# Perceiver block on one core: weights split a group ahead inside the projection loop, x loaded further ahead, keys transposed in another bank

## Chip, core and metric

One NeuronCore of one Trainium2 chip. The metric is device time of one execution in microseconds (us); lower is better. The five compute engines (TensorE or PE, VectorE or DVE, ScalarE or ACT, GpSimd or POOL, and SyncE or SP, which issues most transfers) each run their own instructions in order and wait for one another by semaphores. PEld is TensorE's weight load, which overlaps its matmuls.

## What is computed

x is 64 batches of 64 tokens of 512 numbers, float32. Three steps each add to x:

```python
x = x + cross_attention(layernorm(x), ctx)   # 32 heads of 16, 8 kv heads, 128 context rows, mask, softmax
x = x + ssm(layernorm(x))                    # below
x = x + moe(layernorm(x))                    # softmax over 64 experts, top 8, weights @ expert_bias
# ssm: proj = x @ in_proj_w.T -> gate (4096), x/B/C channels (4096 + 1024 + 1024), dt (64)
#   causal 4-tap conv and silu on x/B/C; dt = softplus(dt + bias); state decays by exp(dt * A), 64 heads, 8 groups
#   y = C.state + D*x; y = y * silu(gate) scaled by its group's rms; out = (y * norm_weight) @ out_proj_w.T
```

The kernel's attention normalizes with layernorm inside each pair; the two large weight matrices are used as float16 pairs (high part and low part of a scaled weight), so each is split once: a sum of squares gives a bound, a power of two from it is the scale, then high = f16(w*scale) and low = w*scale - high. The pieces go to DRAM and are read back where they are used.

## The kernel before

The work runs in four stages, one after the other; in each, every engine has its order written out by hand, with semaphores (`Signal.at(turn, n)`) between them.

**Pair stage** (`a_turns`, 32 turns, one pair of batches, 128 rows, each). A turn has two halves of the heads. Half by half: `pe_scores` (PE) fills banks 0 to 3; `dve_mask` (L344) brings them to `prob`; `dve_softmax` takes the row minimum (L356) and subtracts it on DVE for half the heads (L360), `pool_subtract` (L366) on POOL for the others; `act_exp` (L373); `pe_values` transposes the probabilities (L391) through banks 4 and 5, from which `act_copy_probs` (L438) copies, and weighs the values (L407); `act_outT` (L421), `pe_back` (L428), and `dve_out`: reciprocal (L448), product (L450), and the sum onto x (L456). For the pair two ahead, `norm_pair` (DVE L261 to L266), `pool_rstd` (L279) and `apply_norm` (DVE L273) make the normed x; `pe_front_x`, `act_front_x`, `pe_front_k`, `act_front_k` turn it and the keys (x in bank 6, keys in bank 4); `pool_values` (L286) brings the values over. In every turn a thirty-second of the input weights is also split: `act_w_square` (L204), `pe_w_total`, `dve_w_scale` (L219 to L229), `act_w_high` (L234, L237), `pool_w_low` (L242), loaded and stored by SP.

DVE's order in a turn i is: mask(i, half 1), out(i-1, half 1), norm_pair(i+2), softmax(i, half 1), apply_norm(i+2), w_scale, mask(i+1, half 0), out(i, half 0), softmax(i+1, half 0).

**Token stage** (`b_turns`, 8 tiles of 512 tokens): layernorm again (L524 to L540), transposes, the f16 pair of the normed x stored to DRAM (`xt`), dt by softplus (ACT L682 to L688, DVE) and the decays (L694) stored to DRAM. Each turn also splits an eighth of the output weights: POOL multiplies by the norm weight (L585), ACT squares (L594), PE sums, DVE scales, ACT (L624) and DVE (L629) make the two parts.

**Group loop** (`c_pe_turn`, `c_act_turn`, `c_dve_turn`, `c_pool_turn`: 8 groups of 8 tiles, 64 turns): ten projections of 12 matmuls (L801), conv (ACT L926, DVE L1040), silu (L931), gates, the scan (DVE L1053) and the head products (L816), the gated square and its sums (ACT L903 and L908, POOL L1099 and L1101, PE L831 `norm_sums`), and the output products (L841). `turn_x` (L863) is PE's transpose of the conv's result. SP loads the next group's weights during a group's last turn.

**Expert stage** (`d_turns`): the last step, 8 tiles.

## Time and profile before

| | us |
|---|---|
| median of 3 runs | 3705.02 (3698.08 to 3713.47) |
| the profiled execution | 3699.33, its span 3697.7 |
| busy in the span: PE, DVE, ACT, POOL | 3280.5, 2905.7, 1826.9, 717.1 |
| mean granted TensorE clock | 0.948 |

The span runs from the first to the last instruction of the profiled execution, the time has 1.6 us more. Busy shares are means over four stages that differ, so they are to be read by stage: the pair stage lasts to about 640 us, the token stage from 654 to 836, the group loop to about 3540, the expert stage to the end.

### The profile page before, as it was taken

The page shows a single profiled execution, that of the slowest core. Times are in us where ns is not written, and L with a number is a line of the kernel's source. Part 1 is how long each engine was busy: PE and PEld are TensorE (multiplying, and loading weights), DVE is VectorE, ACT ScalarE, POOL GpSimd, SP SyncE. Part 2 cuts the span into 40 slices and gives each one's busy share as a digit, 9 for nine tenths or more (in the row PEclk, how much of TensorE's full clock was granted, in tenths as well). Part 3 has the DMA queues.
Part 4 walks back from the last instruction along what each step waited for, and adds up shares of the span by engine and source line. Part 5 has one row for each costly group of instructions (what it writes and reads, how often), then busy time and mean ns, then how long its engine had stood idle before and what let it go on. Part 6 is the DMA issues. An engine that isn't in the chain of part 4 may idle for free. (4 is left out here: it accounts for less than half of the span.)

```text
span 3697.7 us, 77996 instructions
## 1 busy us (share of the span) xinstructions
PE 3280.5 (89%) x28026; PEld 1798.1 (49%) x28026; DVE 2905.7 (79%) x4296; ACT 1826.9 (49%) x2491; POOL 717.1 (19%) x435
## 2 busy tenths in 40 slices
PE   5666666339999999999999999999999999999965
PEld 4444454224555555555555555555555555555533
DVE  8999997657777777777777777777777777777778
ACT  5777777444444444444444444444444444444433
POOL 3444454331111111111111111111111111111123
PEclk9888888669999999999999999999999999999987
DMA  2222222442112221211221132122212112211102
GB/s 80 83 88 87 95 88 71 181 166 70 45 45 76 66 57 45 85 46 56 85 57 45 45 85 68 45 50 80 55 58 75 57 45 54 82 63 45 34 12 80
DMA packets 86179, 254.28 MB, mean 69 GB/s; under 512 B 11520, under 2 KB 20352, under 8 KB 72832
## 3 DMA queue, kind: packets, MB, share of 16 engines
q1 hardware_dynamic: 84992, 245.45, 21.9%
q0 software_dynamic: 1152, 8.39, 0.6%
q8 instruction: 19, 0.31, 0.0%
q14 instruction: 16, 0.13, 0.0%
HBM read 206.63 MB, written 47.19 MB: 69 GB/s over the span
## 5 line engine op out<-in xcount | busy, mean ns | idle before, releaser
L801 PE MATMUL bank<-work 128*128 128x512 f16 x7680 | 1713.3, 379 | 0.0
L801 PEld LDWEIGHTS bank<-work 128*128 128x128 f16 x7680 | 736.4, 98 | 860.7 <-issue 2.4
L1040 DVE SCALAR_TENSOR_TENSOR work<-bank,cw,work 128x488 f32<-128x488 f32 (+2 forms) x1152 | 842.4, 731 | 282.3 <-ACT work L926 211.9
L841 PE MATMUL bank<-work 128*128 128x512 f16 x3120 | 707.0, 380 | 2.6 <-DVE acc L1023 2.6
L926 ACT ACTIVATE work<-bank,cb,cw 128x512 f32<-128x512 f32 x384 | 297.4, 775 | 746.2 <-PE bank L801 742.1
L931 ACT ACTIVATE work<-work 128x512 f32<-128x512 f32 x384 | 242.0, 630 | 732.2 <-DVE work L1040 732.2
L1099 POOL TENSOR_TENSOR work<-work 128x1024 f32<-128x1024 f32 x65 | 153.2, 2357 | 2047.4 <-ACT work L908 2047.4
L841 PEld LDWEIGHTS bank<-work 128*128 128x128 f16 x3120 | 305.7, 98 | 329.1 <-issue 5.9
L1023 DVE SCALAR_TENSOR_TENSOR acc<-bank,work,acc 128x512 f32 x260 | 194.0, 747 | 215.3 <-PE bank L841 215.1
L1053 DVE TENSOR_TENSOR_SCAN work<-work,eye 128x512 f32<-128x512 f32 x256 | 304.1, 1209 | 0.0
L391 PE MATMUL bank<-ident,work 128*128 128x128 f32 x1024 | 178.7, 332 | 134.5 <-ACT work L373 105.6
L1046 DVE TENSOR_TENSOR work<-bank,dt_tok 128x512 f32<-128x512 f32 x256 | 174.9, 683 | 95.8 <-PE bank L863 95.8
L391 PEld LDWEIGHTS bank<-ident,work 128*128 128x128 f32 x1024 | 145.0, 171 | 161.5 <-issue 106.7
L366 POOL TENSOR_TENSOR work<-work,small 128x1024 f32<-128x1024 f32 x64 | 187.8, 2934 | 100.8 <-DVE small L356 100.8
L979 DVE TENSOR_TENSOR work<-work,bank 128x512 f32<-128x512 f32 x260 | 166.4, 683 | 34.5 <-PE bank L816 34.5
L947 ACT ACTIVATE work<-work,dsk 128x512 f32<-128x512 f32 x256 | 182.9, 714 | 10.4 <-ACT work L931 6.4
L939 ACT ACTIVATE work<-bank,w_unscale 128x512 f32<-128x512 f32 x256 | 172.7, 675 | 1.6
L438 ACT ACTIVATE work<-bank 128x512 f32<-128x512 f32 x256 | 142.9, 593 | 54.1 <-PE bank L391 53.9
L816 PEld LDWEIGHTS bank<-work 64*64 64x64 f32 x8320 | 134.0, 135 | 73.2 <-issue 73.1
L816 PE MATMUL bank<-work 64*64 64x64 f32 x8320 | 151.8, 222 | 18.8 <-POOLq L1498 18.8
L1061 DVE TENSOR_TENSOR work<-work,bank 128x512 f32<-128x512 f32 x256 | 167.3, 679 | 0.0
L344 DVE SCALAR_TENSOR_TENSOR work<-bank,work 128x512 f32<-128x512 f32 x256 | 158.5, 681 | 10.3 <-PE bank L333 10.3
(148 smaller groups left out, 3518.2 us busy)
## 6 DMA issues: line engine op xcount, KB each, us to landing
work<-xt SPq DMA_DIRECT2D x64, 1024.0 KB, 4.8
work<-da SPq DMA_DIRECT2D x128, 512.0 KB, 6.9
work<-in_w_in SPq DMA_DIRECT2D x16, 768.0 KB, 4.3
w_split<-work SPq DMA_DIRECT2D x16, 768.0 KB, 3.3
work<-w_split SPq DMA_DIRECT2D x24, 512.0 KB, 3.6
acc<-in_x SPq DMA_DIRECT2D x32, 256.0 KB, 3.9
work<-in_w_in SPq DMA_DIRECT2D x16, 512.0 KB, 3.6
w_split<-work SPq DMA_DIRECT2D x16, 512.0 KB, 2.7
```

The costliest lines, as they stand in the source:

```text
L366: pool.tensor_tensor(heads, heads, low[:, half, 8:16].unsqueeze(2).broadcast_to([P, 8, T_CTX]), ALU.subtract) \
L391: mm = pe.transpose(bank[4 + m % 2][:, h * P:(h + 1) * P], prob[:, half, m, h * T_CTX:(h + 1) * T_CTX], ident[:, :])
L801: mm = pe.matmul(b[:, :], w_g[:, n, w_part, k, :], xT[:, par, x_part, k, :], start=s == 0, stop=s == len(steps) - 1)
L816: mm = pe.matmul(bank[4 + 2 * half + b][64 * (h % 2):64 * (h % 2) + 64, (h // 2) * P + q2 * SEQ:(h // 2) * P + (q2 + 1) * SEQ], dtx[64 * b ...
L841: mm = pe.matmul(bank[6 + q % 2][:, :], yn[:, y_part, t, q * P:(q + 1) * P], w_o[:, w_part, t, :], start=s == 0, stop=s == len(steps) - 1)
L926: act.activation(cv[:, n % 3, :], bank[PLACE[n] % 3][:, :], ACT.Identity, bias=cb[:, bass.ds(i, 1)], scale=cw[:, bass.ds(i, 1), 3]).then_i ...
L931: act.activation(bc[:, n, :] if n < 2 else xs[:, n - 2, :], cv[:, n % 3, :], ACT.Silu) \
L947: act.activation(y[:, t, :], xs[:, t, :], ACT.Copy, scale=dsk[:, bass.ds(g * 4 + t, 1)]).then_inc(c_xd.sem, 1)
L1023: dve.scalar_tensor_tensor(out=a, in0=bank[6 + q % 2][:, :], scalar=rs[:, q:q + 1], in1=a, op0=ALU.mult, op1=ALU.add).then_inc(c_acc.sem, 1)
L1040: dve.scalar_tensor_tensor(out=o[:, :, s:], in0=h[:, :, 0:SEQ - s], scalar=cw[:, bass.ds(i, 1), tap], in1=o[:, :, s:], op0=ALU.mult, op1=A ...
L1046: dve.tensor_tensor(dtx[:, :, t * P:(t + 1) * P].rearrange("p q (h c) -> p q h c", c=HP), bank[4 + t % 2][:, :].rearrange("p (q h c) -> p ...
L1053: dve.tensor_tensor_scan(mm_sb[:, q, :], da[:, q, :], eye[:, :], 0.0, ALU.mult, ALU.add) \
```

## The change

- The input and output weights come as one array `w_all` of 896 columns a unit (640 of the input weights, 256 of the output weights), 8 units a group. Group 0 is squared in 8 turns of the pair stage (turns 2 to 9) and split in 8 others (10 to 17). Group 1 is squared in the 8 turns of the token stage. In the group loop, turn `it` splits a unit of the next group (`act_scale`, `act_high`, `pool_low`) and squares one of the group after it (`act_square`); a group's scale is made when the next group begins (`pe_total`, `dve_bound`). The arrays are padded, so the last groups split and square units that nobody reads.
- In the pair stage the normed x is made by ACT (`act_norm`, after two more small POOL operations) instead of by DVE, and the sum onto x by POOL (`pool_residual`) instead of by DVE.
- The keys are transposed in bank 6, after the normed x has been copied out of it, in the middle of the first half's probabilities, on PE and on ACT.
- SP loads x two pairs further ahead and the context apart from it. The small weights of the token stage are loaded at the start, the group loop's first weights before the pair stage ends, and those of the expert stage after the group loop.
- In the token stage the norm weight, the squares, scales and parts of the output weights are gone; `b_dve_stats` runs one tile further ahead, POOL clears `gs` there, and the first transfers of the group loop are issued in the last turn.

The core of the diff; lines of the spare semaphore `stand` are left out without a mark:

```diff
+        def load_square(sp, u, first=False):
+            if not first:
+                sp.wait_ge(q_sq.sem, q_sq.at(u - 1, 2))
...
+        def load_split(sp, u, first=False):
+            if not first:
+                sp.wait_ge(p_lo.sem, p_lo.at(u - 1, 1))
...
+        def store_split(sp, u):
+            sp.wait_ge(p_lo.sem, p_lo.at(u, 1))
...
+            sp.dma_start(wo_d[:, :, bass.ds(u * O_UNIT, O_UNIT)], p_half[:, :, W_UNIT:UNIT]).then_inc(p_st.sem, 16)
+        def act_square(act, u, col, t, group):
+            act.wait_ge(q_in.sem, q_in.at(u, 16))
+            if not (isinstance(group, int) and group == 0):
+                act.wait_ge(w_tot.sem, w_tot.at(group - 1, 1))
...
+        def pe_total(pe, group, into, by):
+            pe.wait_ge(q_sq.sem, q_sq.at(group * TILES + TILES - 1, 2))
+            pe.matmul(into, by, sums[:, :], start=True, stop=True).then_inc(w_tot.sem, 1)
+        def dve_bound(dve, group, total, first=False):
+            dve.wait_ge(w_tot.sem, w_tot.at(group, 1))
+            if not first:
+                dve.wait_ge(p_sc.sem, p_sc.at(group * TILES - 1, 2))
...
+            dve.tensor_reduce(bound[:, 0:2], total.rearrange("p (m u) -> p m u", m=2), AX_X, ALU.add).then_inc(w_sc.sem, 1)
+            dve.wait_ge(w_sc.sem, w_sc.at(group, 1))
...
+            dve.tensor_scalar(bound[:, 2:4].bitcast(U32), bound[:, 0:2].bitcast(U32), 1, EXPONENT,
+                              ALU.logical_shift_right, ALU.bitwise_and).then_inc(w_sc.sem, 1)
+            dve.wait_ge(w_sc.sem, w_sc.at(group, 2))
...
+        def act_scale(act, u, t, group):
+            act.wait_ge(p_in.sem, p_in.at(u, 16))
+            act.wait_ge(w_sc.sem, w_sc.at(group, 7))
...
+            act.activation(p_buf[:, 0:W_UNIT], p_buf[:, 0:W_UNIT], ACT.Copy, scale=bound[:, 6:7]).then_inc(p_sc.sem, 1)
+            act.activation(p_buf[:, W_UNIT:UNIT], p_buf[:, W_UNIT:UNIT], ACT.Copy, scale=one(o_fac, t)).then_inc(p_sc.sem, 1)
+        def act_high(act, u, first=False):
+            act.wait_ge(p_sc.sem, p_sc.at(u, 2))
+            if not first:
+                act.wait_ge(p_st.sem, p_st.at(u - 1, 32))
...
+        def pool_low(pool, u):
+            pool.wait_ge(p_hi.sem, p_hi.at(u, 1))
...
+        def load_x(sp, i, first=False):
             if not first:
                 sp.wait_ge(a_x.sem, a_x.at(i - 1, 16))
             sp.dma_start(acc_pair(i), x_v[i]).then_inc(a_x.sem, 16)
...
+        def load_ctx(sp, i, par, first=False):
+            if not first:
                 sp.wait_ge(a_front.sem, a_front.at(i - 2, 2))
                 sp.wait_ge(a_v.sem, a_v.at(i - 2, 1))
...
-        def apply_norm(dve, i, first=False):
-            dve.wait_ge(a_rstd.sem, a_rstd.at(i, 1))
-            if not first:
-                dve.wait_ge(a_front.sem, a_front.at(i - 1, 1))
-            dve.tensor_scalar(xh.rearrange("p (r g d) -> p r g d", r=REPS, d=HD),
-                              acc_pair(i).rearrange("p (g r d) -> p r g d", r=REPS, d=HD), mv[:, 0:1], rstd,
-                              ALU.subtract, ALU.mult).then_inc(a_xh.sem, 1)
...
+        def act_norm(act, i, first=False):
+            act.wait_ge(a_rstd.sem, a_rstd.at(i, 3))
+            if not first:
+                act.wait_ge(a_front.sem, a_front.at(i - 1, 1))
+            act.activation(xh.rearrange("p (r g d) -> p r g d", r=REPS, d=HD),
+                           acc_pair(i).rearrange("p (g r d) -> p r g d", r=REPS, d=HD), ACT.Identity,
+                           scale=rstd, bias=shift[:, 1:2]).then_inc(a_xh.sem, 1)
...
-                mm = pe.transpose(bank[4][:, b * T_CTX:(b + 1) * T_CTX], ctx_sb[:, par, b, :], ident[:, :])
+                mm = pe.transpose(bank[6][:, b * T_CTX:(b + 1) * T_CTX], ctx_sb[:, par, b, :], ident[:, :])
...
+            if middle is not None:
+                middle()
             turn_probs(2)
...
+                if m == 2 and middle is not None:
+                    middle()
                 act.wait_ge(a_pt.sem, a_pt.at(i, 4 * half + m + 1))
...
+        def pool_residual(pool, i, half):
+            pool.wait_ge(a_out.sem, a_out.at(i, 2 * half + 2))
+            if half == 0:
+                pool.wait_ge(a_xh.sem, a_xh.at(i, 1))
             x_half = acc_pair(i).rearrange("p (g r d) -> p r g d", r=REPS, d=HD)[:, 2 * half:2 * half + 2]
-            if half == 0:
-                dve.wait_ge(a_xh.sem, a_xh.at(i, 1))
-            dve.tensor_tensor(x_half, x_half, att.rearrange("p (r g d) -> p r g d", r=2, d=HD), ALU.add) \
-                .then_inc(a_out.sem, 1)
...
+        def a_turns(engine, turn, between=None):
             turn(0, 0, 0, first=True)
             turn(1, 0, 1)
-            with engine.Fori(1, PAIRS // 2 - 1) as r:
-                turn(2 * r, r, 0)
-                turn(2 * r + 1, r, 1)
+            with engine.Fori(SQUARES, SPLITS) as r:
+                for par in range(2):
+                    turn(2 * r + par, r, par, square=(r - SQUARES) * 2 + par, tile=r - SQUARES)
+            if between is not None:
+                between()
+            with engine.Fori(SPLITS, SPLITS + 4) as r:
+                for par in range(2):
+                    turn(2 * r + par, r, par, split=(r - SPLITS) * 2 + par, tile=r - SPLITS)
+            with engine.Fori(SPLITS + 4, PAIRS // 2 - 1) as r:
+                for par in range(2):
+                    turn(2 * r + par, r, par)
...
+        def c_pe_group(pe, g):
+            pe.wait_ge(c_m.sem, c_m.at(g * TILES - 1, 4))
+            pe_total(pe, g + 1, bank[3][:, 256:256 + 2 * TILES], ones)
+        def c_dve_group(dve, g):
+            dve.wait_ge(w_tap.sem, w_tap.at(g, 1))
+            dve_bound(dve, g + 1, bank[3][:, 256:256 + 2 * TILES])
+        def c_act_group(act, g):
+            act.wait_ge(w_tap.sem, w_tap.at(g, 1))
...
             tap(0)
             silu(0)
             gate(0)
+            act_scale(act, it + TILES, j, g + 1)
             tap(1)
             square_gated(act, it, 1 - par)
             gate(1)
+            act_high(act, it + TILES)
             silu(1)
             square(act, it)
             tap(2)
...
             skip(3)
+            act_square(act, it + 2 * TILES, j * 2 + par, j, g + 2)
...
+        def c_pool_turn(pool, it, last=False):
+            if not last:
+                pool_low(pool, it + TILES)
             pool.wait_ge(c_sq.sem, c_sq.at(it, 1))
...
                 projected(sp, it, 3)
                 load_weights(sp, g + 1, 2, 4, c_wxa)
+                store_split(sp, it + TILES)
+                load_split(sp, it + TILES + 1)
                 projected(sp, it, CT + GATES - 1)
+                sp.wait_ge(p_st.sem, p_st.at(it + TILES, 32))
...
+            if not (final and not last):
+                store_split(sp, it + TILES)
+                load_split(sp, it + TILES + 1)
...
+            load_square(sp, it + 2 * TILES + 1)
...
+                load_x(sp, i)
+            for i in range(2, 4):
+                load_ctx(sp, i, i % 2)
+            with sp.Fori(SQUARES + 1, SPLITS + 1) as r:
+                for par in range(2):
+                    load_x(sp, 2 * r + par + 2)
+                    load_ctx(sp, 2 * r + par, par)
+                    load_square(sp, (r - SQUARES - 1) * 2 + par + 1)
+            with sp.Fori(SPLITS + 1, SPLITS + 5) as r:
+                for par in range(2):
+                    load_x(sp, 2 * r + par + 2)
+                    load_ctx(sp, 2 * r + par, par)
+                    store_split(sp, (r - SPLITS - 1) * 2 + par)
+                    load_split(sp, (r - SPLITS - 1) * 2 + par + 1)
+            with sp.Fori(SPLITS + 5, PAIRS // 2 - 1) as r:
+                for par in range(2):
+                    load_x(sp, 2 * r + par + 2)
+                    load_ctx(sp, 2 * r + par, par)
...
+                if not first:
+                    pool_residual(pool, i - 1, 1)
                 if not late:
                     pool_rstd(pool, i + 2)
                 pool_subtract(pool, i, 1)
                 if not late:
                     pool_values(pool, i + 2, par, r + 1)
+                pool_residual(pool, i, 0)
                 if not last:
                     pool_subtract(pool, i + 1, 0)
-                if not first:
-                    pool_w_low(pool, i - 1, 1 - par)
+                if split is not None:
+                    pool_low(pool, split)
...
+            pool.memset(gs, 0.0).then_inc(c_gate.sem, 4)
             pool.memset(mm_sb, 0.0).then_inc(c_m.sem, 4)
             pool.memset(dtx, 0.0).then_inc(c_dtx.sem, 4)
+            pool_taps(pool, 0)
...
                 if not last:
                     act_front_x(act, i + 1)
-                act_copy_probs(act, i, 0, first)
+                act_copy_probs(act, i, 0, first, middle=None if last else lambda: act_front_k(act, i + 1))
                 act_outT(act, i, 0)
-                if not last:
-                    act_front_k(act, i + 1)
                 act_exp(act, i, 1)
+                if not late:
+                    act_norm(act, i + 2)
                 act_copy_probs(act, i, 1)
                 act_outT(act, i, 1)
-                if not first:
-                    act_w_high(act, i - 1, 1 - par)
-                act_w_square(act, i, r, par, first)
                 if not last:
                     act_exp(act, i + 1, 0)
+                if square is not None:
+                    act_square(act, square, square, tile, 0)
+                if split is not None:
+                    act_scale(act, split, tile, 0)
+                    act_high(act, split, first=False)
...
+                act_square(act, TILES + u, u, r - par, 1)
...
                     norm_pair(dve, i + 2)
                 dve_softmax(dve, i, 1)
-                if not late:
-                    apply_norm(dve, i + 2)
-                if not first:
-                    dve_w_scale(dve, i - 1, r - 1 + par, 1 - par, isinstance(i, int) and i == 1)
...
                     pe_front_x(pe, i + 1)
-                pe_values(pe, i, 0, par, first)
-                if not first:
-                    pe_w_total(pe, i - 1, i if last else i + 1)
+                pe_values(pe, i, 0, par, first,
+                          middle=None if last else lambda: pe_front_k(pe, i + 1, 1 - par, r + par))
                 if not last:
-                    pe_front_k(pe, i + 1, 1 - par, r + par)
                     pe_scores(pe, i + 1, 0)
```

`dve_bound` goes on with the scale of both matrices, its reciprocal and the four factors `o_fac` (eight small operations in all). The lambda of DVE's `a_turns` and a `between` of PE make group 0's scale between turns 9 and 10.

## Rows read from the trace of the kernel before

**Rows 1.** Windows: span and length, busy us (count) per engine, TensorE clock, DMA.

```profile
300.00:500.00 200.00, 135.61 (x1812) 99.27 (x1812) 186.68 (x270) 149.57 (x218) 96.07 (x51) 0.85 0.26 91
...
700.00:760.00 60.00, 25.57 (x95) 16.29 (x94) 37.90 (x75) 31.18 (x46) 18.23 (x9) 0.67 0.44 164
...
1000.00:2000.00 1000.00, 1000.00 (x8056) 517.05 (x8055) 774.58 (x1092) 451.19 (x592) 113.17 (x78) 1.00 0.21 60
```

**Rows 2.** Groups by form, 100 to 600 us: busy, mean ns, idle before.

```profile
L366 POOL TENSOR_TENSOR work<-work,small 128x1024 f32<-128x1024 f32 x51 | 149.7, 2934 | 67.0 <-DVE small L356 67.0
...
L273 DVE TENSOR_SCALAR work<-acc,small 128x512 f32 x26 | 55.1, 2120 | 0.0
...
L456 DVE TENSOR_TENSOR acc<-acc,work 128x256 f32 x52 | 48.6, 934 | 9.5 <-DVE work L450 7.6
...
L229 DVE RECIPROCAL work<-work 128x1 f32<-128x1 f32 x26 | 4.0, 155 | 0.0
```

**Rows 3.** Timeline, two pair turns: start, length, instruction, [idle before <-releaser].

```profile
299.09 1.22 DVE L360 TENSOR_TENSOR work<-work,small 128x1024 f32<-128x1024 f32 x1
...
304.46 1.09 ACT L438 ACTIVATE work<-bank 128x512 f32<-128x512 f32 x2 [0.26 <-PE bank L391]
...
306.41 1.08 PE L407 MATMUL bank<-work 128*32 128x128 f32 x32 [1.50 <-DVE work L450]
...
307.68 0.40 POOL L286 COPY work<-work 128x256 f32<-128x256 f32 x1 [5.61 <-PE bank L407]
...
310.27 2.48 DVE L344 SCALAR_TENSOR_TENSOR work<-bank,work 128x512 f32<-128x512 f32 x4
...
317.87 1.23 DVE L360 TENSOR_TENSOR work<-work,small 128x1024 f32<-128x1024 f32 x1
...
330.81 3.10 POOL L242 TENSOR_TENSOR work<-work 128x1536 f16<-128x1536 f32 x1
...
332.28 1.92 DVE L456 TENSOR_TENSOR acc<-acc,work 128x256 f32 x1 [0.17 <-DVE work L450]
```

**Rows 4.** Groups, 700 to 760 us (three tiles of the token stage).

```profile
L629 DVE SCALAR_TENSOR_TENSOR work<-work 128x2048 f16<-128x2048 f32 x3 | 7.1, 2351 | 2.9 <-ACT work L624 2.9
L624 ACT ACTIVATE work<-work 128x2048 f16<-128x2048 f32 x3 | 6.2, 2063 | 0.0
L594 ACT ACTIVATE work<-work 128x2048 bf16<-128x2048 f32 x3 | 5.7, 1909 | 16.6 <-POOL work L585 16.6
```

**Rows 5.** Timeline, 636 to 837 us: pairs' end, token stage, first group.

```profile
636.89 0.66 PE L428 MATMUL bank<-ident,work 128*128 128x128 f32 x4 [0.72 <-ACT work L421]
...
646.08 1.28 ACT L1539 ACT_TABLE_LOAD   x1
...
654.41 2.47 DVE L524 BATCH_NORM_STATS2 work<-acc 128x6 f32<-128x512 f32 x4 [9.72 <-DMA work<-in_a_log]
...
669.30 6.42 DVE L532 TENSOR_SCALAR work<-work 128x4 f32<-128x4 f32 x1
...
673.88 1.81 POOL L1471 MEMSET work<- 128x2048 f32 x1
...
674.23 0.67 ACT L682 ACTIVATE work<-bank,work 64x512 f32<-64x512 f32 x1
...
813.25 0.67 ACT L682 ACTIVATE work<-bank,work 64x512 f32<-64x512 f32 x1
...
836.16 1.99 PE L816 MATMUL bank<-work 64*64 64x64 f32 x64 [18.81 <-POOLq L1498]
```

**Rows 6.** Timeline of one turn of the group loop, 1021 to 1041 us.

```profile
1021.94 2.33 DVE L1053 TENSOR_TENSOR_SCAN work<-work,eye 128x512 f32<-128x512 f32 x2
...
1024.56 2.36 POOL L1099 TENSOR_TENSOR work<-work 128x1024 f32<-128x1024 f32 x1 [35.21 <-ACT work L908]
...
1029.01 0.97 PEld L831 LDWEIGHTS bank<-work 128*128 128x128 f32 x8
...
1040.86 0.42 PEld L863 LDWEIGHTS bank<-ident,work 128*128 128x128 f32 x4 [0.47 <-ACT work L931]
```

More of the change, by code:

```diff
@@ L183, in w_tiles @@
-        def w_tiles(r, par):
-            return bass.ds(r * sum(W_TURN) + par * W_TURN[0], W_TURN[par])
-        def load_w(sp, r, par, first=False):
+        a_out = signal("a_out", 4)
+        a_res = signal("a_res", 2)
+        q_in = signal("q_in", 16)
+        q_sq = signal("q_sq", 2)
+        w_tot = signal("w_tot", 1)
+        w_sc = signal("w_sc", 7)
+        w_tap = signal("w_tap", 1)
+        p_in = signal("p_in", 16)
+        p_sc = signal("p_sc", 2)
+        p_hi = signal("p_hi", 1)
@@ L373, in act_exp, with pe_values @@
                 act.activation(heads, heads, ACT.Exp, scale=-1.0).then_inc(a_exp.sem, 1)
-        def pe_values(pe, i, half, par, first=False, last=False):
+        def pe_values(pe, i, half, par, first=False, middle=None):
             def turn_probs(m):
@@ L1390, in _ @@
                 sp.dma_start(dst, src).then_inc(consts_in, 16)
-            load_pair(sp, 0, 0, first=True)
-            load_pair(sp, 1, 1, second=True)
-            load_w(sp, 0, 0, first=True)
-            load_w(sp, 0, 1, first=True)
-            load_pair(sp, 2, 0)
-            load_pair(sp, 3, 1)
-            with sp.Fori(2, PAIRS // 2) as r:
-                for par in range(2):
-                    load_pair(sp, 2 * r + par, par)
-                    store_w(sp, r - 2, par)
-                    load_w(sp, r - 1, par)
@@ L1451, in _, with turn @@
             pool_subtract(pool, 0, 0)
-            def turn(i, r, par, first=False, late=False, last=False):
+            def turn(i, r, par, first=False, late=False, last=False, square=None, split=None, tile=None):
+                if not first:
+                    pool_residual(pool, i - 1, 1)
                 if not late:
@@ L1588, in _, with turn @@
             dve_softmax(dve, 0, 0)
-            apply_norm(dve, 1)
-            def turn(i, r, par, first=False, late=False, last=False):
+            def turn(i, r, par, first=False, late=False, last=False, square=None, split=None, tile=None):
                 dve_mask(dve, i, 1, first)
                 if not first:
-                    dve_out(dve, i - 1, 1)
+                    dve_out(dve, i - 1, 1, isinstance(i, int) and i == 1)
                 if not late:
@@ L1619, in b_turn @@
                 if not last:
-                    b_dve_stats(dve, u + 1)
+                    b_dve_norm(dve, u + 1)
                 b_dve_dt(dve, u, first)
-                if not last:
-                    b_dve_norm(dve, u + 1)
-                dve_wo_scale(dve, u, first)
+                if not (last or late_turn(u)):
+                    b_dve_stats(dve, u + 2)
                 if not last:
@@ L1674, in _, with turn @@
             pe_scores(pe, 0, 0, first=True)
-            def turn(i, r, par, first=False, late=False, last=False):
+            def turn(i, r, par, first=False, late=False, last=False, square=None, split=None, tile=None):
                 pe_scores(pe, i, 1)
@@ L1698, in b_turn @@
             def b_turn(u, r, par, first=False, last=False):
-                b_pe_tok(pe, u, first)
-                pe_wo_total(pe, u, first)
                 if not last:
                     b_pe_x(pe, u + 1)
+                b_pe_tok(pe, u, first)
+                if not last:
                     b_pe_dt(pe, u + 1)
```

388 lines of the change are left out of this document (163 added, 225 removed).

## The prediction

> **What bounds the kernel now.** I read the windows first, since the four stages have different limits. In the pair stage DVE is busy 186.7 of 200 us while PE has 136, ACT 150 and POOL 96; in the token stage no engine is busy for more than two thirds of the window; in the group loop PE is busy for all of 1000 us at a granted clock of 1.00, and DVE has a quarter to spare [rows 1]. So three questions follow: what leaves DVE in the pair stage, which chain of waits sets a tile in the token stage, and whether the work that moves into the group loop stays off PE's path there.
>
> A pair turn is 19.23 us (26 of L273 in 500 us), of which DVE works 17.95 (186.7/200 of it). L273 takes 2.12 us for 512 numbers a partition, and L456 0.93 on average for 256 [rows 2]. The reader is to see that neither is its own work: one L456 starts 1.47 us after POOL's L242, lasts 1.92, and ends just after L242 does [rows 3]. DVE is held there by what POOL is doing. In the token stage L532, four numbers a partition, lasts 6.42 us until POOL's second memset ends at 675.69, so a hold can outlast one POOL instruction [rows 5].
>
> In the token stage a tile takes 19.86 us (674.23 to 813.25 is seven). Each begins with ACT's L594 waiting 5.5 us for POOL's product with the norm weight; the softplus of the tile is queued behind it on ACT [rows 4, 5].
>
> **The pair stage, part by part.** DVE loses L273 (2.12), two of L456 (1.87) and the four scale operations (0.62, by L229's 0.155): 17.95 - 4.61 = 13.3. It kept 1.28 us of small waits a turn; with these its floor is 14.6 us [rows 1, 2]. That is one bound. The other comes from two loops of waits that DVE's work used to cover.
>
> *Loop 1, second half.* Count from S, DVE's subtraction for half 1 (299.09). The last copy of probabilities ends at 305.55, S + 6.46; half of the weighing (0.54) and the next scores (32 small matmuls as in the weighing, 1.1) bring S + 8.1 [rows 3]. `act_norm` now sits between the exponentials and those copies; it has no row, the nearest is a 512-number ACT pass, half of L438's 1.09 and a little, 0.6. So the mask of the next half 1 may begin at S + 8.7. From that mask to the next S took 7.60 (310.27 to 317.87), less the 1.0 that L456 had in it: 6.6 [rows 3]. Sum 15.3; the wait at PE ends last by little.
>
> *Loop 2, first half, through POOL.* `pool_values` waits for the last weighing, S + 7.7, and takes 0.40; behind it now stands `pool_residual`, for which I take 0.7 (a quarter of L366's 2.93 for a quarter of its size; bounds 0.5 and 1.5); only then the subtraction of the next half 0, which so starts at about S + 8.9, 2 us after its data [rows 2, 3]. Its end is at S + 11.9. From the end of POOL's subtraction to the end of scores took 8.1 - 3.0 = 5.1 in loop 1; here ACT also has the copy of the normed x and two of the keys in between, three short passes of about 0.5 each: scores end at S + 18.5. DVE then needs mask, out, reduction and subtraction, 14.6 - 6.6 - 1.2 = 6.8, and after the next mask the 6.6: S + 31.9 for two turns, **16.0 us a turn**. I add 0.5 for holds of DVE's subtraction beside POOL's residual and for PE's clock, 0.85 in this stage, and take 16.5; the ends are 14.6 (DVE's floor) and 17.5.
>
> The squares (8 turns) put two ACT passes ahead of the copies in loop 2: 896 numbers at L594's 1.91 for 2048 are 0.8, with the fixed part of two passes and two accumulator reads about 1.7, half of it per turn: 17.35. The splits (8 turns) put 2.3 us on ACT (three passes), then `pool_low`, 896 of L242's 1536 numbers in 3.10, 1.8; behind it on POOL wait the residual, three small operations and the next subtraction [rows 3, 4]. Round that whole loop I count 19.5, as much as a turn before; ends 17.5 and 20.5. SP's store waits for `pool_low` with the next loads of x behind it; x is then still four turns ahead, which costs nothing.
>
> Sum: 15 x 16.5 + 8 x 17.35 + 8 x 19.5 = 542, with 4 for the scale between turns 9 and 10 and a later start, against 31 x 19.23 = 596: **-50**.
>
> **Between the stages.** PE ends the last pair at 637.55 and DVE could add it to x by 638.3, but the token stage starts at 654.41, behind the last split and small loads issued after it [rows 5]. Both are gone from there: **-16**.
>
> **The token stage.** DVE's 37.9 of 60 us [rows 1] are 12.5 a tile; less L629 (2.35) and four small operations (0.6) it is 9.6, and with waits 9.9. ACT loses L594 and L624 (4.0 of 10.3) and gains the squares (1.7), so 8.0, PE has 8.5: DVE sets the tile [rows 1, 4]. The stage took 181.8 from 654.41 to 836.16. Now: 13 until the first softplus (it was 19.8, with 5.5 of wait and 1.9 of L594 in it), 7 x 9.9 = 69, and 12 after the last (22.9 before, with L624, L629, the store of the output weights and a clearing of 4096 numbers, two L1471, in it). POOL now clears 8192 numbers a partition early in this stage, four times L1471's 1.81; the layernorm of tile 1 has operations of the kind that L532 shows held, so I add 5 (bounds 0 and 7) [rows 5]. Sum 99: **-82**.
>
> **The group loop.** Each turn gets 896 numbers of squares, of scaling and of the high part on ACT (4 us, against 55% idle), `pool_low` on POOL, three transfers on SP's queue, and once a group a small matmul and eight small DVE operations, before which DVE is idle anyway. What is late can be seen from two rows: PE already waits 0.47 for ACT at `turn_x` (L863) in this turn, so DVE has no slack before it; and POOL's sums start at 1024.56 and take 2.36 and half as much again, ending 0.8 before PE's L831 needs them at 1029.01 [rows 6]. `act_high` goes ahead of ACT's silu, and `pool_low` (about 1022.2 to 1024) falls on DVE's two scans, 1021.94 to 1024.27 [rows 6]. If neither holds the other it ends 0.5 before the sums: cost 0. If it waits for both scans, the sums end 1.5 late and PE stands still for 0.7 a turn. The scan beside POOL is not shown; L360, with L366 begun 0.05 behind it, keeps its 1.22 [rows 2, 3], and L456 does not keep its length. I take half, 0.4 a turn over 64 turns: **+25**; ends 0 and 45. For SP: the store of the last split and the wait for its landing come before the load of the gate weights, which are used half a turn later; no cost.
>
> The Trainium skill's page "GPSIMD Engine Reference", section "Key points", says that GpSimd shares its SBUF interfaces with VectorE and contends with DVE instructions in a 2-port mode or with two SBUF inputs. The trace agrees for L456, which has two such inputs (1.92 beside L242). The scan, too, reads two tensors from SBUF, so by that rule the 45 is nearer than the 0, and the sum below would be 20 us higher.
>
> **The sum.** -50 - 16 - 82 + 25 = -123 on the span of 3697.7, whose execution took 3699.33: **3576**. That execution was 5.7 us under the median of the runs (3705), and the runs spread by 15.
>
> **The rivals.**
> 1. *DVE's floor holds throughout the pair stage* (PE's clock rises once PE idles less, the loops hide). 31 x 14.6 + 28 for squares, splits and the start: 481, -115, in all 3511. For it: DVE's 93%. Against: the subtraction behind values and residual on POOL. 0.10.
> 2. *The pair stage stays at 19 us*, now bound by the POOL-ACT-PE loop everywhere: only the other terms, 3626. For it: every loop above is within 20% of it. 0.15.
> 3. *The scans cost their full 0.7 us*: 3596. For it: L456. 0.15.
> 4. *Slower.* A scan held by `pool_low` may be held, as L532 was, until POOL has also done its two sums (1.8 + 2.4 + 1.2 = 5.4 us) in every turn. Break-even is 148/64 = 2.3 us of PE standing still a turn; with 4.5 the time would be about 3840. Against: POOL waits for ACT's square between `pool_low` and the sums, and L456 was let go at once. 0.05.
> 5. *ACT reloads its table between Identity and Exp.* Two loads of 1.28 [rows 5] in 32 turns on the loop, +82: 3658. No row has the two side by side. 0.03.
>
> The Trainium skill's page "ScalarE: Activation LUTs", section "Table sets: the hidden batching unit", counts identity among the functions that every set has; by that the fifth rival falls away.
>
> **How the numbers follow.** The forecast (0.52, with what lies between the cases) is 3576; its own range, from the ends of the pair turn (-28 to +15) and the token stage (-5 to +15), is 3545 to 3600. The range for 8 in 10 leaves out the slow case, the reload and about half each of the first two rivals' tails: 3515 to 3632. A measurement of this kernel tells about 0.5% (18 us) from no change. Every case but the fourth is faster by more than that, so 0.92 faster, 0.03 the same (a dear group loop with an unchanged pair stage), 0.05 slower.
>
> **What would show it.** Right: DVE busy under 90% in the pair stage with its mask waiting for PE's scores, 16 to 17 us a plain turn, 19 to 20 in turns 10 to 17; the token stage at 9 to 11 us a tile with DVE the busiest; PE waiting for POOL's sums or ACT's silu by less than 0.7 us in a group turn. Wrong: `pool_values` not late, group turns over 43 us, table loads in the pair stage, or a PE wait for the gate weights at a group's start.

## The result and the profile after

The changed kernel takes 3559.4 us (median of four runs, 3558.9 to 3561.0) against 3703.3 for the kernel before: a ratio of 0.961 (95% interval 0.959 to 0.963). The forecast was 3576, with 3515 to 3632 as its range. The profiled execution took 3560.95, its span is 3559.2, 138.5 less than before. By stage, from the same rows as in the forecast (first statistics of tile 0, first `heads_out`, first and last `total_square`):

| | before | after | difference | forecast |
|---|---|---|---|---|
| start of the token stage | 654.41 | 574.95 | -79.5 | -66 |
| token stage | 181.8 | 103.9 | -77.9 | -82 |
| group loop, 64 turns | 2690.6 | 2712.4 | +21.8 | +25 |
| rest (last group turn, expert stage) | | | -2.9 | 0 |

Windows of the changed kernel in the late pair stage, the token stage and the group loop, with the columns of [rows 1]:

```profile
400.00:500.00 100.00, 73.13 (x1076) 51.32 (x1060) 88.13 (x123) 70.28 (x113) 52.59 (x51) 0.93 0.08 21
610.00:640.00 30.00, 19.41 (x84) 10.74 (x84) 29.07 (x67) 24.96 (x53) 3.52 (x7) 0.94 0.52 179
1000.00:2000.00 1000.00, 1000.00 (x7956) 514.38 (x7954) 803.89 (x1105) 519.39 (x754) 178.78 (x103) 1.00 0.32 94
```

DVE, the third number, falls from 93% to 88% in the pair stage and is now the bound of the token stage (29.07 of 30). In the group loop PE is still busy throughout, and DVE has 29 us more in 1000 than before. The seven small operations of `dve_bound`, once a group, are 3.6 of them (21 in this window); no other was added, so the rest is time in which DVE is held. The groups of the late pair stage (400 to 540 us), answering [rows 2]:

```profile
L399 POOL TENSOR_TENSOR work<-work,small 128x1024 f32<-128x1024 f32 x18 | 45.4, 2525 | 10.3 <-DVE small L389 10.3
L377 DVE SCALAR_TENSOR_TENSOR work<-bank,work 128x512 f32<-128x512 f32 x72 | 44.6, 682 | 13.0 <-PE bank L366 12.8
...
L494 POOL TENSOR_TENSOR acc<-acc,work 128x256 f32 x18 | 15.1, 837 | 9.7 <-DVE work L486 9.7
...
L313 ACT ACTIVATE work<-acc,small 128x512 f32 x9 | 7.2, 798 | 0.0
...
L322 POOL COPY work<-work 128x256 f32<-128x256 f32 x8 | 5.3, 666 | 40.5 <-PE bank L437 40.5
```

The mask (L377) now waits for PE's scores (L366), and POOL's values (L322) for PE's last weighing (L437). Every term that had no row has one: the normed x on ACT is 0.80 us, POOL's sum 0.84. One half of a turn in time, answering [rows 3]:

```profile
446.14 1.22 DVE L393 TENSOR_TENSOR work<-work,small 128x1024 f32<-128x1024 f32 x1
...
447.38 0.40 POOL L322 COPY work<-work 128x256 f32<-128x256 f32 x1 [5.01 <-PE bank L437]
447.73 0.73 POOL L494 TENSOR_TENSOR acc<-acc,work 128x256 f32 x1
...
448.42 1.90 POOL L399 TENSOR_TENSOR work<-work,small 128x1024 f32<-128x1024 f32 x1
448.45 2.48 DVE L377 SCALAR_TENSOR_TENSOR work<-bank,work 128x512 f32<-128x512 f32 x4 [1.08 <-PE bank L366]
...
450.35 1.06 ACT L406 ACTIVATE work<-work 128x1024 f32<-128x1024 f32 x1 [1.56 <-POOL work L399]
```

This is the forecast's second loop: values, sum, and only then the subtraction, 2.3 us after DVE began its own, with ACT waiting for it. But the subtraction takes 1.90 here, not the 2.93 it takes beside DVE's.

From one BATCH_NORM_STATS2 of a pair to the next, a turn is 17.14 us where it squares (60.23 to 180.23), 18.86 where it splits (221.36 to 353.39), 16.06 in the last ten (371.13 to 531.71). Between turns 9 and 10, where the scale of group 0 is made, stands a gap on PE, which by `pe_total` waits there for ACT's last square (it ends at 199.28):

```profile
199.38 0.58 PE L222 MATMUL bank<-work 128*128 128x16 f32 x2 [6.51 <-issue]
```

PE's last transpose of the last pair ends at 574.28, against 637.55 before, and the token stage begins 0.7 us behind it, against 16.9. So of the 79.5 us by which the token stage starts earlier, 63.3 are the pair stage's and 16.2 lie between the stages. The token stage and its end, answering [rows 4, 5]:

```profile
585.27 3.51 POOL L1503 MEMSET work<- 128x4096 f32 x1
...
587.12 6.80 DVE L581 TENSOR_SCALAR work<-acc,work 128x512 f32<-128x512 f32 x4
...
601.20 1.91 DVE L581 TENSOR_SCALAR work<-acc,work 128x512 f32 x4
...
673.88 1.81 POOL L1519 MEMSET work<- 128x2048 f32 x1 [13.37 <-DMA da<-work]
...
678.31 0.58 PE L222 MATMUL bank<-work 128*128 128x16 f32 x2 [19.22 <-POOLq L1524]
```

The norm of tile 1, beside the clearing, is 4.9 us longer than that of tile 2; and PE stands idle for 19.2 us ahead of the loop. POOL waits 13.4 us of that time for the last store of decays to land, before it clears what the loop needs. A group turn, answering [rows 6]:

```profile
1077.96 3.87 DVE L1059 TENSOR_TENSOR_SCAN work<-work,eye 128x512 f32<-128x512 f32 x2
...
1078.88 1.87 POOL L272 TENSOR_TENSOR work<-work 128x896 f16<-128x896 f32 x1 [12.74 <-ACT work L267]
...
1081.09 2.89 POOL L1107 TENSOR_TENSOR work<-work 128x1024 f32<-128x1024 f32 x1 [0.35 <-ACT work L911]
...
1111.32 10.63 PE L789 MATMUL bank<-work 128*128 128x512 f16 x48
...
1128.00 0.42 PEld L853 LDWEIGHTS bank<-ident,work 128*128 128x128 f32 x4 [0.47 <-issue]
...
1140.27 0.42 PEld L853 LDWEIGHTS bank<-ident,work 128*128 128x128 f32 x4 [0.36 <-ACT work L934]
```

The two scans beside POOL's low part (L272) take 3.87 us instead of 2.33. Yet turns grew only from 42.05 and 42.25, in alternation, to 42.30 and 42.65, and the first of each pair has the same waits on PE in both kernels. There the 0.25 us is in the projections: 48 took 10.53 us before and take 10.63, 2.1 ns each. 120 a turn, 64 turns: 16 of the 22 us. In the kernel before:

```profile
1054.54 10.53 PE L801 MATMUL bank<-work 128*128 128x512 f16 x48
```

### The profile page after: what moved, and what is told of

Read it like the earlier page. It is cut to its first block and busy times, and to the rows that moved or that the text cites. A ratio compares the mean times of both kernels' runs of the same rounds, so it can differ in the third digit from the quotient of the medians.

```text
span 3559.2 us, 79867 instructions
## 1 busy us (share of the span) xinstructions
PE 3271.4 (92%) x27964; PEld 1765.9 (50%) x27964; DVE 2847.9 (80%) x4095; ACT 1926.8 (54%) x2907; POOL 840.4 (24%) x604
## 5 line engine op out<-in xcount | busy, mean ns | idle before, releaser
L272 POOL TENSOR_TENSOR work<-work 128x896 f16<-128x896 f32 x72 | 153.7, 2135 | 1796.6 <-ACT work L267 1796.6
L1059 DVE TENSOR_TENSOR_SCAN work<-work,eye 128x512 f32<-128x512 f32 x256 | 402.4, 1593 | 0.0
L421 PE MATMUL bank<-ident,work 128*128 128x128 f32 x1024 | 161.7, 308 | 67.9 <-ACT work L472 34.2
L377 DVE SCALAR_TENSOR_TENSOR work<-bank,work 128x512 f32<-128x512 f32 x256 | 158.6, 681 | 77.3 <-PE bank L366 77.0
L1107 POOL TENSOR_TENSOR work<-work 128x1024 f32<-128x1024 f32 x65 | 199.3, 3066 | 11.3 <-ACT work L911 11.3
L406 ACT ACTIVATE work<-work 128x1024 f32<-128x1024 f32 x128 | 133.6, 1055 | 86.2 <-DVE work L393 44.0
L421 PEld LDWEIGHTS bank<-ident,work 128*128 128x128 f32 x1024 | 127.1, 156 | 94.9 <-issue 42.5
L399 POOL TENSOR_TENSOR work<-work,small 128x1024 f32<-128x1024 f32 x64 | 160.1, 2502 | 37.2 <-DVE small L389 37.2
L1013 DVE SCALAR_TENSOR_TENSOR work<-work 128x1024 f16<-128x1024 f32 x130 | 160.7, 1277 | 0.0
```

Of the source, the lines that this page charges most:

```text
L421: mm = pe.transpose(bank[4 + m % 2][:, h * P:(h + 1) * P], prob[:, half, m, h * T_CTX:(h + 1) * T_CTX], ident[:, :])
L1059: dve.tensor_tensor_scan(mm_sb[:, q, :], da[:, q, :], eye[:, :], 0.0, ALU.mult, ALU.add) \
L1107: pool.tensor_tensor(y[:, 0:2, :], y[:, 0:2, :], y[:, 2:4, :], ALU.add).then_inc(c_ssum.sem, 1)
```

## The experiments

All are edits of the changed kernel; ratios are to the kernel before, with 95% intervals, and that of the changed kernel is 0.961 (0.959 to 0.963). The runs were made in rounds, in which the kernel before had medians from 3701.7 to 3707.3 us, so a difference of some us between medians says little; the lengths of stages are from the profiled executions.

**Where the projections' operands begin.** The weights and x of the loop lie one after another in one array. By its layout both began 48 bytes past a multiple of 64 before, and 4 bytes past one after, where odd-sized buffers came ahead of them.

```diff
         o_fac = view(4)
+        view(15)
         c_free = used[0]
```

> The changed kernel with 15 unused words ahead of the group weights, so that the weights and x of the group loop begin on a multiple of 64 bytes instead of 4 bytes past one (before the change it was 48 past one). Theory: of the 0.33 us by which a group turn became longer, 0.25 is no wait at all but 2.1 ns more for each of the 120 projection matmuls, because of where their operands begin. Then 48 projections take 10.53 us again instead of 10.63, a turn 42.4 and 42.05, and the time is 16 us less, about 3543. Rival: the 2.1 ns come from the transfers that now run through the loop, or from the high and low parts of the weights lying apart: then nothing changes, 3559. The forecast's own account (the scans beside POOL) also says no change here.

3553.9 us, 0.959 (0.957 to 0.960). Projections are 10.53 again and the first turns 42.05, as the theory said. But the second ones stay at 42.63, with waits that grew to 0.57 and 0.44: the loop is 8.8 us shorter, not 16, as another chain takes over.

```diff
+        view(15)
         xT = halves(view(2, 2, KT, TOK // 2))
```

> The changed kernel with the 15 unused words between the group weights and x: x, the moving operand of the projections, begins at a multiple of 64 bytes, the weights stay 4 bytes past one. If the moving operand costs the 2.1 ns, this is the run that moved both: 48 projections in 10.53 us, turns of 42.05 and 42.63, 3552. If the weights cost it: 10.63, turns of 42.30 and 42.65, 3559.

3545.2 us, 0.957 (0.956 to 0.959); the same turns, 42.05 and 42.63, from x alone:

```profile
1106.74 10.53 PE L790 MATMUL bank<-work 128*128 128x512 f16 x48
...
1123.42 0.42 PEld L854 LDWEIGHTS bank<-ident,work 128*128 128x128 f32 x4 [0.57 <-issue]
```

So it is the start of the moving operand that costs 2.1 ns in 221; transfers and the order of the weights' parts are ruled out. The median is 9 us under that with both moved, but the two intervals overlap. Of the 6.5 that the spans show, none are in the loop (0.3 longer here): 2.5 lie ahead of it and 4.3 behind it, where the expert stage's buffers begin at `c_free`, which the first of the two edits moved too; that was not followed.

**POOL's low part beside the scans.** On POOL, `pool_low` from the head of `c_pool_turn` to its end:

```diff
-            if not last:
-                pool_low(pool, it + TILES)
             pool.wait_ge(c_sq.sem, c_sq.at(it, 1))
...
             pool.tensor_tensor(rr, ms, half_neg[:, :], ALU.pow).then_inc(c_r.sem, 1)
+            if not last:
+                pool_low(pool, it + TILES)
```

> The changed kernel with POOL's low part in the group loop moved behind the two sums and the power, away from DVE's scans. The forecast's account: the scans beside it are held (1.94 us each instead of 1.21) and the turn pays for it; then the two scans take 1.21 again. By the waits that the trace of the changed kernel shows, PE can get back only 0.08 us a turn, 5 us in all: 3554. If the held scans were behind the whole 0.33 us, it is 21 us: 3538. Rival: no change, or some us more, since the low part now stands beside the convolutions and DVE's low part of y.

3558.8 us, 0.960 (0.959 to 0.962). The two scans take 2.33 again, and the loop is 1.3 us shorter. The timeline says why they had cost so little, and the group by form what is held in their place:

```profile
1118.58 2.33 DVE L1059 TENSOR_TENSOR_SCAN work<-work,eye 128x512 f32<-128x512 f32 x2
1121.96 0.72 DVE L1046 SCALAR_TENSOR_TENSOR work<-bank,cw,work 128x488 f32<-128x488 f32 x1 [1.04 <-ACT work L929]
```

```profile
L1013 DVE SCALAR_TENSOR_TENSOR work<-work 128x1024 f16<-128x1024 f32 x110 | 160.3, 1496 | 0.0
```

Behind the scans DVE waits 1.04 us for ACT here, 1.43 in the other turn of the pair; at least two thirds of the hold of 1.54 fell into that wait. In its new place the low part holds `y_low`, 1496 ns instead of 1277. The next run puts it behind `y_low`, with the operand start mended too:

```diff
+            if not last:
+                pool.wait_ge(c_ylo.sem, c_ylo.at(it, 2))
+                pool_low(pool, it + TILES)
```

> The changed kernel with the group weights and x at a multiple of 64 bytes (as in the run that did that alone) and POOL's low part of a unit put behind the power and behind DVE's low part of y, where DVE's next operations read PSUM. Theory: the longer group turn has two causes that hide each other: 2.1 ns a projection matmul, and a chain over DVE's held operations, which took half of the first one's gain in the run that moved only the weights (turns of 42.05 and 42.63). Without both, turns are 42.05 and 42.25 as before the change, 21 us less than the changed kernel: 3538. Rival: the longer second turn comes from ACT's extra passes (4 us a turn), not from POOL: then turns stay at 42.05 and 42.6, 3551.

3540.1 us, 0.956 (0.953 to 0.958), turns of 42.05 and 42.31: the loop is 19.0 us shorter, 2.8 over that before the change. Scans (1209 ns) and `y_low` (1277) are as before, and so is PE's one wait in the second turn of a pair, 0.47 in [rows 6]:

```profile
1133.50 0.42 PEld L854 LDWEIGHTS bank<-ident,work 128*128 128x128 f32 x4 [0.48 <-ACT work L935]
```

ACT's added passes and the added transfers are still in these turns, so they cost at most the 2.8 that are left, and the rival falls. Mended singly, the two causes gave back 8.8 and 1.3.

**The pair stage: which of its edits are worth what.** First ACT's normed x back on DVE, behind `dve_softmax(i, 1)`:

```diff
-                    act_norm(act, i + 2)
...
+                    apply_norm(dve, i + 2)
```

> The changed kernel with the normed x made by DVE again, behind its subtraction, and without POOL's two small operations and ACT's pass. Theory (the forecast's first step): this is 1.9 us of DVE held beside POOL's subtraction, on the path to the next mask in a stage where DVE is busy 80 to 88%: a turn longer by 1 to 2 us, 3590 to 3620. Rival: DVE has 2 to 3 us of idle time a turn and ACT's second half gets 0.8 us shorter, so nothing is lost: 3555 to 3565.

3565.6 us, 0.962 (0.960 to 0.964): 6 us by the medians, 2.4 by the profiled execution, all of them in this stage; the interval overlaps that of the changed kernel, so a cost is not shown. DVE is busy 106.31 us of 110 (390 to 500 us) and late turns are 16.6 us, but those with squares are shorter than in the changed kernel. Then POOL's sum onto x back on DVE:

```diff
-                pool_residual(pool, i, 0)
...
+                dve_residual(dve, i, 0)
```

> The changed kernel with the sum onto x made by DVE again, two operations a turn. Theory: they are 0.4 us each alone and up to 0.9 beside POOL (934 ns on average before), ahead of DVE's reduction; POOL's subtraction starts 0.7 us earlier. With DVE at 14 of 15.9 us a turn, a turn gets longer by 0.3 to 1.2 us: 3570 to 3595. Rival: what bounds the first half is POOL's chain of values, sum and subtraction; then this is like putting the subtraction first, half as strong: 3545 to 3552.

3576.5 us, 0.965 (0.963 to 0.967): 17 us. Here is a half of a late turn:

```profile
442.17 0.42 DVE L486 TENSOR_TENSOR work<-bank,small 128x256 f32<-128x256 f32 x1
442.75 0.43 DVE L494 TENSOR_TENSOR acc<-acc,work 128x256 f32 x1
```

The sum is 0.43 us on DVE in all turns, as no low part of POOL stands beside it any more. Where TensorE's clock was low in the changed kernel too it costs nothing: 17.07 us with squares, 18.55 with splits. All is lost in the last ten turns, 17.7 us with a granted clock of 0.84 (390 to 500 us), against 16.06 and 0.94 in the changed kernel. DVE is busy 91.63 of these 110 us, so it is not the bound there. Whether the longer turn brings the lower clock or the lower clock the longer turn, this run does not separate. And both:

> The changed kernel with both the normed x and the sum onto x made by DVE again, as before the change: what is left of it in the pair stage is that the weights are split in 8 turns instead of all, and the keys in another bank. If the two moves add up, the time is 6 + 17 us over the changed kernel: 3583. Forecast's floor: DVE works 14.0 + 2.1 + 0.9 = 17.0 us a late turn and is the bound, so turns of 17.0 to 17.5 and 3585 to 3600. Rival: the two moves matter only together, because without either DVE is the bound all the time: near 19 us a turn, 3630 and more.

3582.6 us, 0.967 (0.966 to 0.969). The two add up, and the late turn is 17.5 us with DVE busy 104.65 of 110, within the floor's 17.0 to 17.5; both accounts expected about this time. Now the keys, in bank 4 and behind `act_outT`, with the waits they had there. On PE (ACT's copies move likewise):

```diff
-                pe_values(pe, i, 0, par, first,
-                          middle=None if last else lambda: pe_front_k(pe, i + 1, 1 - par, r + par))
+                pe_values(pe, i, 0, par, first)
                 if not last:
+                    pe_front_k(pe, i + 1, 1 - par, r + par)
                     pe_scores(pe, i + 1, 0)
```

> The changed kernel with the keys transposed in bank 4 again, behind the weighing of the first half, and copied by ACT behind outT. Theory: the scores of the next pair then wait again for the key transposes and two copies (0.4 and 0.85 us) that start only when outT is done, so a turn is 1.0 to 1.7 us longer: 3590 to 3612. The forecast gave the bank no price; by it: 3559 within 5.

3603.3 us, 0.973 (0.971 to 0.974): 44 us, the most of any part of the change that was undone. Bank and place went back together; no run separates them. PE in a late turn:

```profile
440.65 0.44 PE L341 MATMUL bank<-ident,work 128*128 128x128 f32 x2
442.25 1.12 PE L367 MATMUL bank<-work 32*64 32x256 f32 x32 [1.16 <-ACT work L353]
```

The key transposes and two copies on ACT stand between the weighing and the scores, 1.6 us in which PE does 0.4. Late turns are 17.1 us, those with squares 19.05, those with splits 20.5.

Then POOL's order, the subtraction ahead of values and sum:

```diff
+                if not last:
+                    pool_subtract(pool, i + 1, 0)
                 if not late:
                     pool_values(pool, i + 2, par, r + 1)
                 pool_residual(pool, i, 0)
-                if not last:
-                    pool_subtract(pool, i + 1, 0)
```

> The changed kernel with POOL's subtraction for the next first half put ahead of the values and the sum onto x. Theory (the forecast's second loop): the first half is late because this subtraction starts 2.3 us after its data, so a plain turn falls from 15.9 us by 0.5 to 1.2, and 30 turns give 15 to 36 us: 3523 to 3544; POOL's subtraction then takes 2.9 us instead of 1.9, beside that of DVE. Rival: the other loop or DVE ends last anyway, and the turn stays at 15.9: 3559 within 5.

3548.4 us, 0.957 (0.956 to 0.959): 11 us. Squaring turns fell to 16.0 and splitting ones to 17.1, but the late ones rose to 17.1. PE in an early and in a late turn of this kernel, the transposes of probabilities:

```profile
80.85 1.09 PE L421 MATMUL bank<-ident,work 128*128 128x128 f32 x8 [0.84 <-ACT work L406]
...
439.35 1.97 PE L421 MATMUL bank<-ident,work 128*128 128x128 f32 x8 [2.48 <-ACT work L406]
```

Eight transposes take 1.09 us or 1.97: the two levels of TensorE's clock. After the longer wait they run at the lower one. That this in turn makes the next wait long again would explain why the state lasts, but no run shows it. The windows of early, splitting and late turns:

```profile
62.00:158.00 96.00, 67.42 (x990) 47.59 (x992) 83.84 (x115) 74.14 (x131) 52.00 (x49) 0.94 0.16 51
225.00:345.00 120.00, 85.21 (x1230) 59.71 (x1223) 98.07 (x134) 93.28 (x149) 70.97 (x65) 0.90 0.26 80
390.00:500.00 110.00, 86.04 (x1132) 62.49 (x1132) 88.14 (x119) 72.72 (x117) 55.45 (x51) 0.79 0.06 17
```

The granted clock, third from the end, is 0.94, 0.90 and 0.79 here; in the changed kernel it is 0.85, 0.81 and 0.94 over the same windows. Then the old order in the late turns alone:

```diff
+                early = tile is not None or first
+                if early:
+                    pool_subtract(pool, i + 1, 0)
...
-                if not last:
+                if not (last or early):
                     pool_subtract(pool, i + 1, 0)
```

> The changed kernel with POOL's subtraction first in the turns that square or split (up to turn 17), and the changed kernel's own order in the turns after them. Theory: the order is worth 1.2 us in the early turns, and in the late ones the two orders sit in two states of TensorE's granted clock (0.94 with 15.7 to 15.9 us a turn, 0.79 to 0.85 with 17.1), so the order of the late turns decides: 15.9 there again, 3559 - 23 = 3536. Rival: the state is carried over from the splits: the late turns stay at 17.1 whatever the order, 3548.

3545.3 us, 0.957 (0.955 to 0.960), with runs from 3540 to 3552, so no faster beyond the noise than the run before. Late turns are at 16.0 and 0.94 again, so the rival falls. But the squaring turns, the same instructions as in the run before, are now at 16.8 and 0.84 (turn 1, ahead of them, has the old order here). The order does not settle the state by itself; what does is open.

**The end of the token stage.** SP's last store of decays ahead of the loads for the loop:

```diff
+                    store_da(sp, u, first)
                     for n in range(2):
                         sp.wait_ge(b_st[n].sem, b_st[n].at(0, 16))
                         sp.dma_start(xT[:, n], xt_d[n]).then_inc(c_xt[n].sem, 16)
-                    sp.wait_ge(b_da.sem, b_da.at(0, 16))
-                    load_da(sp, 0, 0)
+                        if n == 0:
+                            sp.wait_ge(b_da.sem, b_da.at(0, 16))
+                            load_da(sp, 0, 0)
```

> The changed kernel with the store of the last decays issued ahead of the loads of x and of the decays for the group loop. Theory: the group loop starts late because POOL waits 13.4 us for that store to land, behind 3 MB that were issued just ahead of it; alone it lands in 4.3 us. Then the loop starts 5 to 9 us earlier: 3550 to 3554. Rival: the loads, now issued 10 us later, are what the first group turn waits for: 3559 or up to 5 more.

3549.2 us, 0.958 (0.956 to 0.959), a little more gain than the theory gave it:

```profile
658.89 0.10 POOL L617 MEMSET work<- 64x8 f32 x1 [5.57 <-ACT work L672]
661.92 1.81 POOL L1521 MEMSET work<- 128x2048 f32 x1 [2.92 <-DMA da<-work]
```

POOL waits 2.9 us for the store instead of 13.4, the token stage is 10.6 us shorter, and the first group turn is only 0.2 longer up to its `total_square`, so the loads, issued later, cost next to nothing.

**Together.**

> What the runs so far found, in one kernel: group weights and x at a multiple of 64 bytes, POOL's low part behind DVE's low part of y, the last store of decays ahead of the loads, the subtraction first on POOL, and gs, mm_sb and dtx cleared at the start of the kernel, when POOL is idle, instead of beside the second layernorm of the token stage (6.8 us there, 1.9 for the others). If they add up: 3559 - 19 - 10 - 11 - 5 = 3514. Rival: each lies partly behind another (the first group turn behind its loads, the pair stage behind TensorE's clock): 3520 to 3535.

3520.3 us, 0.951 (0.949 to 0.952), 1.1% under the changed kernel: not all of it adds up, as the rival had it. The token stage starts 12.7 us earlier and is 13.9 shorter (all norms at 1.9 us), the loop is 19.0 shorter. The late pair turns are again those at the lower clock, 17.1 us, and the expert stage is 4 us longer, as it was by 2 and 3 in the other runs that moved `c_free`; why is open. The old order in the late turns and x alone on a multiple of 64 would be the next version; it was not run.

## Why the prediction was right, and where it was not

**The pair stage** (-50; -63.3) went the way of the forecast's loops: DVE no longer the bound in plain turns, the mask waiting for the scores, the subtraction late behind `pool_values` and `pool_residual`. It starts 9.0 us after DVE's subtraction for half 1 (439.39 to 448.42), where the working had S + 8.9. Four sizes were off. "Its end is at S + 11.9" took the subtraction at its 2.93 us; started after DVE's it takes 1.90, and plain turns are 16.06, not 16.5. Splitting turns, 19.5 in the forecast, are 18.86, squaring ones, 17.35, are 17.14. Against that, "4 for the scale between turns 9 and 10" was too little: PE's turn 9 takes 26.3 us, those before it 17.3, so the gap costs 9. From end to end of PE's work the 15 plain turns took 240.6 us (forecast 247.5), the 8 that square, with the gap, 147.1 (142.8), the 8 that split 146.0 (156): the pair stage gained 13 us more than forecast, with one of the misses in the other direction.

**Between the stages** (-16; -16.2) came as forecast.

What the forecast did not get right is which part is worth what. "DVE loses L273 (2.12), two of L456 (1.87)" gave DVE's loss a price, but undoing the two moves costs 2 to 6 us (not clear of the noise) and 17; the sum onto x costs DVE 0.43 each, not 0.93, once POOL's low part is gone, and its 17 us came together with a lower clock of TensorE in the late turns. The keys' new place is in the sum without a price of its own: "8.1 - 3.0 = 5.1 in loop 1" is from the half in which no keys stood between the weighing and the scores, and was carried to the half in which, before the change, they did. Undoing it costs 44 us. By the start of the token stage the three undone parts are 2.4, 17.4 and 43.2 us. If they add up, which no run with all three shows, they are the whole gain of the pair stage, and taking the split out of most turns would have given little by itself. That x is loaded further ahead was not undone.

**The first rival**, DVE's floor of 14.6 throughout with a faster PE, came half true: the clock rose to 0.94, but in the late turns alone, where they are 16.06. The second, 19 us everywhere, did not come; it is what splitting turns still take.

**The token stage** (-82; -77.9). The hold of 5 us beside the memsets is 4.9. From the first softplus (588.84) to the last (655.49) it is 66.7 us with the hold in it, against 69 + 5: without the hold 8.8 a tile, less than the 9.9 of the sum. The term "12 after the last" failed: it is 23.4, since the working looked for work of the engines there and not at the transfers ahead of the last store. With the store issued first it is 12.7 (654.15 to 666.88). So the size of the stage came near by two misses that cancel in part.

**The group loop** (+25; +21.8) had about the right size for another reason. The contention was there, as 1.5 us on the two scans; PE never waited for POOL's sums, which the full case had 1.5 us late. The step that failed is "so DVE has no slack before it", read from `turn_x` waiting for silu. Behind the scans DVE had about 1 us of wait, in the kernel before too:

```profile
1025.31 2.49 DVE L1040 SCALAR_TENSOR_TENSOR work<-bank,cw,work 128x488 f32<-128x488 f32 x3 [1.05 <-ACT work L926]
```

Most of the hold fell into it, and PE's waits grew by only 0.08 us a turn. The other 16 us are the moving operand's start, which no step of the forecast looked at: that the sum came out at +25 against +21.8 is luck. With the operand's start mended alone, the chain over the scans showed: 42.63 in the second turn of each pair. Each cause hid the other. The case of the slow rival, a scan held until the sums are done, did not come.

The Trainium skill's page "GPSIMD Engine Reference", section "Key points", has DVE instructions with two SBUF inputs contend with GpSimd; by that rule the forecast's cost would have been nearer 45 than 0. The trace agrees with the rule for the scans (3.87 us for the two beside the low part, 2.33 alone) and for `y_low` (1496 ns and 1277), but not with the 45, since most of the hold fell into a wait.

**Table loads** (the fifth rival): one ahead of the first `act_norm`, the next at 573.58, behind the pair stage; Identity and Exp alternate without any.

## What to carry to other kernels

A held or added operation costs what is left after the waits behind it, so read the wait that follows it on its engine before pricing it. When buffers are laid out anew, compare the mean of untouched instructions before looking for new waits, and mend causes together as well as singly, since each can hide the other. An edit that only changes place and order, as that of the keys here, needs a price of its own, even where the sum already has it in its new place.

## What the runs showed of the hardware

- A matmul of 128x512 f16 whose moving operand begins 4 bytes past a multiple of 64 takes 2.1 ns more, of 219, than one at 0 or at 48 bytes past; with the weights moved as well, projections and turns are the same.
- POOL's subtraction of 1024 numbers takes 2.94 us when it starts with DVE's own, 1.90 after it. Two scans take 2.33 us alone and 3.87 beside POOL's low part, and that low part 1.87 to 2.50 there against 1.77 behind `y_low`: both pay.
- The same pair turn can last in two rhythms: the squaring turns with the subtraction first took 16.0 us at a granted clock of 0.94 in one run and 16.8 at 0.84 in another, with the same instructions in these turns.
